# A two-layer gated cross-attention kernel: the row of softmax maxima moves to partition 0, the denominators to mid-step, four key transfers from ScalarE to GpSimd

**Profiler page.** One profiled execution on the slowest core, in us unless ns is written; L12 is line 12 of the kernel. 1 busy time (PEld: TensorE's weight loads), 2 busy tenths in 40 slices (PEclk: granted clock), 3 DMA queues, 4 the chain that ended last, 5 costly groups with the idle time before them and its releaser, 6 DMA issues.

```text
span 375.7 us, 8185 instructions
## 1 busy us (share of the span) xinstructions
PE 324.5 (86%) x3306; PEld 256.5 (68%) x3306; DVE 248.8 (66%) x459; ACT 215.6 (57%) x334; POOL 122.8 (33%) x126
## 2 busy tenths in 40 slices
PE   7785899999999999999899888899999588997235
PEld 7454788887878878778787677878766433765123
DVE  6488765669668576687676318679999623526895
ACT  2633465776657766676565555388766524543553
POOL 5878325419455161353200005316461100001100
PEclk9999699999999999999999999999999968999655
DMA  4496933957939659388492722320000000000000
GB/s 135 151 233 172 168 104 104 234 131 159 214 124 212 143 147 215 100 195 190 121 214 67 259 109 106 131 94 0 1 0 2 0 0 0 2 3 3 0 0 24
DMA packets 14809, 40.08 MB, mean 107 GB/s; under 512 B 3546, under 2 KB 7770, under 8 KB 14772
## 3 DMA queue, kind: packets, MB, share of 16 engines
q1 hardware_dynamic: 13156, 35.16, 36.2%
q0 software_dynamic: 1136, 3.23, 3.8%
q10 hardware_dynamic: 480, 1.18, 1.1%
HBM read 18.13 MB, written 0.23 MB: 49 GB/s over the span
## 4 chain that ended last, share of the span: by engine, by line
PE 57%; DVE 25%; ACT 8%; issue 6%; DMA 2%; ACTq 1%; POOL 1%; SPq 0%; DVEq 0%
PE bank L457 9%; PE bank L384 8%; PE banks L436 8%; DVE rowmax L1228 6%; PE bank L371 5%; PE bank L360 4%; PE banks L746 4%; DVE recip L1196 3%; DMA ctx_nat<-ctx_in 2%; PE bank L861 2%; DVE h_lo L1307 2%; PE bank L466 2%; PE bank L325 2%; ACT probs L970 1%; DVE o_all L1198 1%
## 5 line engine op out<-in xcount | busy, mean ns | idle before, releaser
L1228 DVE TENSOR_REDUCE rowmax<-bank 128x1 f32<-128x500 f32 x168 | 108.5, 675 | 38.5 <-PE bank L457 37.1
L970 ACT ACTIVATE probs<-banks 125x896 f32<-125x896 f32 x96 | 86.3, 916 | 41.9 <-PE bank L384 20.9
L457 PE MATMUL bank<-k_hi,qd_hi 128*128 128x500 f32 x168 | 70.7, 458 | 10.0 <-DVE rowmax L1228 8.1
L436 PE MATMUL banks<-q_st,k_st 97*125 97x224 f32 x384 | 60.4, 288 | 1.6 <-ACT probs L970 1.4
L436 PEld LDWEIGHTS banks<-q_st,k_st 97*125 97x125 f32 x384 | 53.5, 193 | 8.3 <-ACT probs L970 4.3
L457 PEld LDWEIGHTS bank<-k_hi,qd_hi 128*128 128x128 f32 x168 | 30.3, 193 | 24.1 <-issue 13.6
L384 PE MATMUL bank<-probs,v_aug 125*18 125x112 f32 x1536 | 41.5, 260 | 1.3 <-ACT probs L970 1.3
L384 PEld LDWEIGHTS bank<-probs,v_aug 125*18 125x18 f32 x1536 | 35.4, 98 | 8.1 <-ACT probs L970 5.0
L1554 POOL CAST k_hi<-k_f 128x500 fp32r<-128x500 f32 x21 | 12.6, 600 | 84.8 <-ACT k_f L899 84.8
L1614 POOL TENSOR_TENSOR w_lo<-w_sb,w_hi 128x512 fp32r<-128x512 f32 x16 | 22.2, 1398 | 29.6 <-DVE w_hi L1265 29.2
L1543 POOL TENSOR_TENSOR k_lo<-k_f,k_hi 128x500 fp32r<-128x500 f32 x24 | 30.0, 1251 | 4.1 <-ACT k_f L899 1.0
(11 more groups left out here) (253 smaller groups left out, 572.2 us busy)
## 6 DMA issues: line engine op xcount, KB each, us to landing
k_st<-k_hi SPq DMA_DIRECT2D x64, 187.5 KB, 5.9
ctx_nat<-ctx_in SPq DMA_DIRECT2D x9, 750.0 KB
k_st<-k_lo SPq DMA_DIRECT2D x28, 187.5 KB, 7.3
ctx<-ctx_in SPq DMA_DIRECT2D x6, 750.0 KB
w_sb<-w_in POOLq DMA_DIRECT2D x4, 512.0 KB, 11.5
q_st<-qd_hi SPq DMA_DIRECT2D x64, 28.0 KB, 3.2
late<-late_in POOLq DMA_DIRECT2D x1, 861.5 KB, 9.8
q_st<-qd_lo SPq DMA_DIRECT2D x28, 28.0 KB, 3.5
```

The source lines that it names most:

```text
L436: last = mm(bank[2 * (t % 2) + g // 2][0:KT, GC * (g % 2):GC * (g % 2) + GC], k_st[0:97, par, g, KT * t:KT * t + KT], q_st[0:97, par, GC * ...
L457: mm(bank[SBANK + u % 2][:, 0:CH], qd_hi[:, o, 128 * c:128 * c + 128], k_hi[:, o, CH * m:CH * m + CH], start=True, stop=True).then_inc(sem ...
L970: A(probs[0:KT, (NT * b + t) % RING, :].rearrange("p (a c) -> p a c", a=2), ps_all[0:KT, 2 * (t % 2):2 * (t % 2) + 2, 0:2 * GC], ACT.Exp). ...
L1228: V.tensor_reduce(rowmax[:, NCH * c + m:NCH * c + m + 1], bank[SBANK + u % 2][:, 0:CH], AX.X, ALU.max)\
```

**Timings so far.**

| | before |
|---|---|
| median of three runs | 376.4 us |
| profiled execution, its own time | 377.49 us |
| its span in the profile | 375.7 us |
| TensorE matmuls busy | 324.5 us (86%) |
| VectorE busy | 248.8 us (66%) |
| ScalarE busy | 215.6 us (57%) |
| GpSimd busy | 122.8 us (33%) |
| granted TensorE clock, mean | 0.945 of full speed |
| one middle step of the first attention (reciprocal to reciprocal in the chain) | 24.35 us (84.94 to 109.29) |

**Computes.**

```
q = split_heads(layernorm(x) @ Wq + bq)          # 8 x 16 heads x 56 x 8
k = split_heads(ctx @ Wk + bk)                   # 8 x 16 heads x 1500 x 8
v = split_heads(ctx @ Wv + bv)
attn = softmax(q @ k.T / sqrt(8))                # over 1500 keys
x = x + tanh(g_xattn[0]) * (merge_heads(attn @ v) @ Wo + bo)
x = x + tanh(g_ffn[0]) * moe(layernorm(x))       # 8 experts, one chosen per token
x = x + tanh(g_xattn[1]) * one_head_attention(ctx, layernorm(x))
x = x + tanh(g_ffn[1]) * bit_linear_conv_ffn(x)
```

**Patch.** Four things are changed together. The row of maxima moves from partition 96 to partition 0 of the stacks, the three blocks move up by one partition, and the seven products that make the row have one column of weights, where they had that column broadcast to 128. The denominators of batch b-1 are summed after product 12 of the 21 instead of at the end of the step, and normalised by VectorE between reductions 12 and 13; from product 13 on the two banks swap their turns. GpSimd issues the transfers of batch 0's low keys (a semaphore of their own counts them) and writes the ones of the second stack later, behind the first diagonals of step 0. In the opening, the transposes of the last three token tiles and their query product stand further back in the order of TensorE and ScalarE, and the first row product one place further forward.

```diff
+        NORM_AT = 13
+        def row_bank(b, u):
+            return SBANK + (u + (b >= 0 and u >= NORM_AT)) % 2
...
-                            sp.dma_start(k_st[32 * blk:32 * blk + 32, o, g, :].bitcast(fp32),
+                            sp.dma_start(k_st[1 + 32 * blk:33 + 32 * blk, o, g, :].bitcast(fp32),
...
# row_chunks (TensorE)
                         wait(pe, sem("row_placed_v"), b + 1)
-                        wait(pe, sem("recip_done"), b - 1)
+                    if b >= 0 and u == NORM_AT:
+                        pe.wait_ge(sem("row_done"), SROWS * (b + 1) + u)
+                    if u == NORM_AT + 1:
+                        wait(pe, sem("recip_done"), b)
...
-                    mm(bank[SBANK + u % 2][:, 0:CH], qd_hi[:, o, 128 * c:128 * c + 128],
+                    mm(bank[row_bank(b, u)][:, 0:CH], qd_hi[:, o, 128 * c:128 * c + 128],
# spread_maxima (TensorE)
-                    ins = mm(bank[SBANK + c // 4][:, 128 * (c % 4):128 * (c % 4) + 128], negmax[:, c:c + 1].to_broadcast([128, 128]),
-                             ident_r[:, :], start=True, stop=True)
+                    ins = mm(bank[SBANK + c // 4][0:1, 128 * (c % 4):128 * (c % 4) + 128], negmax[:, c:c + 1], ident_r[:, :],
+                             start=True, stop=True)
# opening (TensorE)
+                row_chunks(-1, 0, 1)
                 keys_product(0, 1, bank[0])
-                row_chunks(-1, 0, 2)
+                row_chunks(-1, 1, 2)
...
-                tokens_transposed(1)
-                queries(1)
                 row_chunks(-1, 4, 6)
...
                     if kind == "K":
                         if j == 0:
+                            tokens_transposed(1)
...
                     if kind == "V":
                         if j == 0:
+                            queries(1)
# body (TensorE)
                 row_chunks(b, 12, 13)
+                if b > 0:
+                    pe.wait_ge(sem("row_done"), SROWS * (b + 1) + 12)
+                    denominators(b - 1, bank[5])
                 values(b, 0, 4)
...
                 K(b, 2)
-                if b > 0:
-                    pe.wait_ge(sem("row_placed_v"), b + 2)
-                    denominators(b - 1, bank[5])
# opening (ScalarE)
-                        if j == 1:
-                            act.wait_ge(*k_part("lo", 0, NCH - 1))
-                            for g in range(QG):
-                                act.dma_start(k_st[64:96, 0, g, :].bitcast(fp32), k_lo[32 * g:32 * g + 32, 0, :].bitcast(fp32))\
-                                    .then_inc(sem("k_stacked0"), 16)
# steps (VectorE)
-                row_maxima(b, 0, SROWS)
+                row_maxima(b, 0, NORM_AT)
+                if b > 0:
+                    normalise(b - 1, bank[5])
+                row_maxima(b, NORM_AT, SROWS)
                 batch_maxima(b)
                 copy_maxima(b)
-                if b > 0:
-                    normalise(b - 1, bank[5])
# GpSimd
+            pool.wait_ge(*k_part("lo", 0, NCH - 1))
+            for g in range(QG):
+                pool.dma_start(k_st[65:97, 0, g, :].bitcast(fp32), k_lo[32 * g:32 * g + 32, 0, :].bitcast(fp32))\
+                    .then_inc(sem("k_first_lo"), 16)
             diagonal(1, 0)
             diagonal(1, 1)
             key_parts(1)
-            pool.wait_ge(*k_part("lo", 1, NCH - 1))
-            G.memset(k_st[96:97, 1, :, :].bitcast(fp32).rearrange("p g k -> p (g k)"), 1.0).then_inc(sem("k_ones_high"), 1)
-            pool.wait_ge(sem("k_ones_high"), 2)
             for b in range(NB - 2):
                 diagonal(b + 2, 0)
                 diagonal(b + 2, 1)
+                if b == 0:
+                    G.memset(k_st[0:1, 1, :, :].bitcast(fp32).rearrange("p g k -> p (g k)"), 1.0).then_inc(sem("k_ones_high"), 1)
+                    pool.wait_ge(sem("k_ones_high"), 2)
```

More of the change, by code:

```diff
@@ L228, in q_count, with k_count @@
             return 16 * 12 * (b // 2 + 1) - (0 if b % 2 else 16 * 12)
+        def k_count(b):
+            return 16 * 12 * (b // 2 + 1) - (0 if b % 2 else 16 * 4)
         def act_rounds(n):
@@ L274, in body @@
                         for blk, part in enumerate((qd_hi, qd_lo, qd_hi)):
-                            sp.dma_start(q_st[32 * blk:32 * blk + 32, o, GC * g:GC * g + GC].bitcast(fp32),
+                            sp.dma_start(q_st[1 + 32 * blk:33 + 32 * blk, o, GC * g:GC * g + GC].bitcast(fp32),
                                          part[32 * g:32 * g + 32, o, GC * g:GC * g + GC].bitcast(fp32))\
@@ L284, in _ @@
                 for blk in (0, 2):
-                    sp.dma_start(q_st[32 * blk:32 * blk + 32, 0, GC * g:GC * g + GC].bitcast(fp32),
+                    sp.dma_start(q_st[1 + 32 * blk:33 + 32 * blk, 0, GC * g:GC * g + GC].bitcast(fp32),
                                  qd_hi[32 * g:32 * g + 32, 0, GC * g:GC * g + GC].bitcast(fp32)).then_inc(sem("q_first_hi"), 16)
@@ L289, in _ @@
                 for blk in range(2):
-                    sp.dma_start(k_st[32 * blk:32 * blk + 32, 0, g, :].bitcast(fp32),
+                    sp.dma_start(k_st[1 + 32 * blk:33 + 32 * blk, 0, g, :].bitcast(fp32),
                                  k_hi[32 * g:32 * g + 32, 0, :].bitcast(fp32)).then_inc(sem("k_stacked0"), 16)
@@ L303, in _ @@
             for o in range(2):
-                sp.wait_ge(sem(f"k_stacked{o}"), 16 * 12 * NB // 2)
+                sp.wait_ge(sem(f"k_stacked{o}"), k_count(NB - 2 + o))
             sp.wait_ge(sem("row_mm"), SROWS * NB)
@@ L425, in scores @@
                         pe.wait_ge(sem("q_first_lo"), 16 * 4)
+                        pe.wait_ge(sem("k_first_lo"), 16 * 4)
                         pe.wait_ge(sem("k_f_done"), 2 * NCH)
@@ L429, in scores @@
                         pe.wait_ge(sem("k_ones_high"), 2)
-                    pe.wait_ge(sem(f"k_stacked{par}"), 16 * 12 * (b // 2 + 1))
+                    pe.wait_ge(sem(f"k_stacked{par}"), k_count(b))
                     wait(pe, sem(f"q_stacked{par}"), q_count(b))
@@ L935, in opening @@
                         evac_T(n, j, bank[at])
-                        if j == 1:
-                            act.wait_ge(*k_part("lo", 0, NCH - 1))
-                            for g in range(QG):
-                                act.dma_start(k_st[64:96, 0, g, :].bitcast(fp32), k_lo[32 * g:32 * g + 32, 0, :].bitcast(fp32))\
-                                    .then_inc(sem("k_stacked0"), 16)
                     if kind == "K":
+                        if j == 0:
+                            tokens_transposed(1)
                         act.wait_ge(sem("k_mm"), NCH + j + 1)
@@ L947, in copy_maxima @@
                 act.wait_ge(sem("max_row_a"), b + 2)
-                A(q_st[96:97, (b + 1) % 2, 0:512], bank[SBANK][96:97, :], ACT.Copy).then_inc(sem("row_placed_a"), 1)
+                A(q_st[0:1, (b + 1) % 2, 0:512], bank[SBANK][0:1, :], ACT.Copy).then_inc(sem("row_placed_a"), 1)
             def T(b, j):
@@ L957, in K @@
                     if j == 0:
-                        act.wait_ge(sem(f"k_stacked{b % 2}"), 16 * 12 * (b // 2 + 1))
+                        act.wait_ge(sem(f"k_stacked{b % 2}"), k_count(b))
+                        if b == 0:
+                            act.wait_ge(sem("k_first_lo"), 16 * 4)
                     evac_K(b + 2, j, bank[MBANK])
@@ L1172, in _ @@
             V.memset(v_aug[:, :, :, :, DEN + 1].rearrange("p a t g -> p (a t) g"), 0.0).then_inc(sem("v_const"), 1)
-            V.memset(k_st[96:97, 0, 0:2, :].bitcast(fp32).rearrange("p g k -> p (g k)"), 1.0).then_inc(sem("k_ones_low"), 1)
+            V.memset(k_st[0:1, 0, 0:2, :].bitcast(fp32).rearrange("p g k -> p (g k)"), 1.0).then_inc(sem("k_ones_low"), 1)
             dve.wait_ge(sem("x_loaded"), 16)
@@ L1227, in row_maxima @@
                     c, m = row_block(b, u)
-                    V.tensor_reduce(rowmax[:, NCH * c + m:NCH * c + m + 1], bank[SBANK + u % 2][:, 0:CH], AX.X, ALU.max)\
+                    V.tensor_reduce(rowmax[:, NCH * c + m:NCH * c + m + 1], bank[row_bank(b, u)][:, 0:CH], AX.X, ALU.max)\
                         .then_inc(sem("row_done"), 1)
@@ L1237, in copy_maxima @@
                 dve.wait_ge(sem("max_row_v"), b + 2)
-                V.tensor_copy(q_st[96:97, (b + 1) % 2, 512:HQ], bank[SBANK + 1][96:97, 0:HQ - 512]).then_inc(sem("row_placed_v"), 1)
+                V.tensor_copy(q_st[0:1, (b + 1) % 2, 512:HQ], bank[SBANK + 1][0:1, 0:HQ - 512]).then_inc(sem("row_placed_v"), 1)
             queries(0)
@@ L1516, in _ @@
             pool.wait_ge(sem("magic"), 1)
-            G.memset(k_st[96:97, 0, 2:4, :].bitcast(fp32).rearrange("p g k -> p (g k)"), 1.0).then_inc(sem("k_ones_high"), 1)
+            G.memset(k_st[0:1, 0, 2:4, :].bitcast(fp32).rearrange("p g k -> p (g k)"), 1.0).then_inc(sem("k_ones_high"), 1)
             pool.wait_ge(sem("k_ones_high"), 1)
@@ L1551, in key_parts @@
                     if j == 0 and b >= 0:
-                        pool.wait_ge(sem(f"k_stacked{b % 2}"), 16 * 12 * (b // 2 + 1))
```

(9 more changed lines are left out.)

**Estimate beforehand.** VectorE's reductions were taken to pace the opening, TensorE steps 1 to 6. Gains of 3 us (opening), 5 (step 0), 5 (six steps) and 0.8 (spreading) sum to 13.8, kept at 12.5: 364 us, between 359.5 and 369.

**Outcome.** Change in run time: -1.2%.

The kernel takes 372.93 us after the change (median of 20 executions, 368.71 to 375.44) and 376.39 us before it (20 executions, 373.26 to 377.49). The ratio is 0.9884, with a 95% interval of 0.9862 to 0.9906; the slow executions are left out of it, six of the 20 after the change and among them the profiled one. So it is faster by about 1.2%, some 4 us, where 364 us had been forecast. The profiled execution took 374.26 us, its span is 372.1 us. The execution profiled before the change, 377.49 us, was the slowest of its 20; the two spans differ by 3.6 us, the medians by 3.5.

A forecast was written before the change was run, and what follows sets the result against it.

The forecast's parts named there:

- the cast of 4.30 us: Head of step 0: VectorE's cast of 336 columns, held by GpSimd's fill; 3 us for it plus 2 for the clock.
- the transfers of the stacks: Reserve because these have little slack in a shorter step: the summed gain of 13.8 us was kept at 12.5.
- both waits of the opening: VectorE's reductions wait 1.81 us for TensorE, more after ScalarE's 4.99 us issuing low keys; both leave the path: 3 us.
- the spreading products: Seven products, 1.00 us, should halve in each step; the opening's and step 0's add 0.8 us.
- summing the denominators in mid-step: Steps 1 to 6: 0.8 us gained at the head, about 0.5 us lost to denominators and a wait in mid-step.

**Why the prediction was wrong.**

The main cause of what was measured: the largest gain forecast, at the head of step 0 (the first of the attention's eight steps), did not come, because TensorE, no longer held there by VectorE's cast, stood 3.90 us for the load of batch 2's context instead. What was gained in steps 1 to 6 came mostly from the seven one-column products. With those products alone put back to 128 columns the kernel took 375.37 us instead of 372.93, and steps 1 to 6 took 2.5 us more, of the 2.9 us that the change gained there. With the two context loads of the opening cut to a twelfth of their size the changed kernel took 366.71 us, and step 0 took 20.73 us instead of 27.43.

- **That the cast of 4.30 us held step 0, and that its removal was worth 5 us with the clock: this step failed.** The mechanism was right: the cast fell to 0.34 us and TensorE went on at 33.84 us instead of 38.75. But it then stood 3.90 us for batch 2's context, which landed at 38.82 us, and the granted clock fell to 0.54 behind that stand as it had behind the old one. Step 0 shortened by 0.25 us. With GpSimd's fill of ones put back alone, so that the cast took 5.08 us again, the time was the same, 372.35 us. With batch 2's load cut, batch 3's load moved back whole, and the fill put back, TensorE waited for no load and yet stood 5.64 us behind the cast: step 0 took 27.77 us, 7.0 more than with both loads cut, and the time was 370.65 us. Either wait alone is enough to keep step 0 at 27 us. The prediction read who was waited for last in the kernel before and did not ask when the next operand would arrive. It kept back 1.3 us for the transfers of the stacks, and the context's load did not appear in it. In the kernel before the transposes of batch 2 ran at 40.56 us without a wait, so its waits did not show the load. Its trace does hold the landing: the last update of the load's semaphore stands at 36.23 us, 1.3 us later than the 34.96 us at which the changed kernel was ready for it. So the load was close behind already, but not at the same moment as the end of the old stand, 38.75 us; the rest of the new stand is that the load landed 2.6 us later in the changed kernel, though it was issued only 0.17 us later (23.83 against 23.66 us). In the five traced executions of variants with this load whole and in its place it landed between 35.67 and 39.34 us. Whether the change itself puts the load off stays open.
- **That both waits of the opening leave the path, for 3 us: failed.** ScalarE's 4.99 us of issuing were gone, GpSimd issued the same transfers in 1.95 us. Yet the reductions ended 0.39 us earlier only (29.79 us; in the eight traced variants of the changed kernel they ended between 29.07 and 30.14 us). In the place of the old gap of 1.81 us stood one of 1.18 us, in which TensorE had no context of batch 1 before 16.88 us, and smaller ones followed each pair of products. The granted clock of 0.59 between 18 and 22 us in that execution is not the reason: in the execution with the fill put back it was 1.00 there, and the opening ended at 29.78 us against 29.79. Which of the remaining waits sets the opening's length was not tried.
- **That the spreading products would halve: right.** 1.00 to 0.58 us for the seven, and nearly all of the 0.42 us reached the step (24.17 us with 128 columns, 23.77 with one). The load of one column took a median of 82 ns where that of 128 took 190. The Trainium skill (TensorE: Matmul & The Clock Gate, section LDWEIGHTS) says that the load goes with the number of columns and not of rows; the trace agrees in direction, but one column still costs nearly half of 128 in its records, where the section's formula would leave almost nothing; the measurement decides.
- **That summing the denominators in mid-step gives 0.8 us at the head of a step and costs 0.5 us in the middle: right in kind, mis-sized.** Step 1 of the kernel before has no reciprocal at its head and took 23.50 us, the later ones 24.37, so the head cost 0.87 us. In the changed kernel step 1 took 23.75 us, 0.67 more than the 23.08 of the kernel with the denominators put back to the end of the step; that is the cost in mid-step. But the head's gain exists in five steps and the cost in six: net 0.4 us over the attention, where the sum had counted six gains of 0.3 us.
- **The total.** Forecast were 3 us in the opening, 5 in step 0, 5 in steps 1 to 6, and 0.8 for the spreading in the first two; the profile shows 0.4, 0.25 and 2.9. Of the 8.9 us missing in its 12.5, the head of step 0 is the largest part, and the kernel with the cut loads, at 366.71 us, lies inside the range of 359.5 to 369 that had been given; it moves 1.4 MB less, so this tells where the missing time was and does not make the forecast right.

That the fill of ones and the cast exclude each other is shown in four kernels (casts of 4.30, 4.33, 5.08 and 5.29 us, each ending 0.2 us after a fill of 5.1 us; mostly 0.34 us apart from it, and once 1.19 us, ending 0.2 us after an operation of GpSimd's on the key parts). The Trainium skill (SBUF — State Buffer, section Who interferes with whom) says that VectorE's copies and casts in their fast modes and GpSimd's accesses take one pair of ports in turn, the second waiting for the whole instruction. The trace agrees, and it also agrees that reductions are not held: in the kernel with cut loads ten of them took 6.53 us, 0.65 each, from 32.38 us on, while the fill ran from 35.40.

**What to carry to other kernels.**

When a long wait is to be removed, look for the operand that is needed next and ask when it lands, not only whether anyone waits for it now: behind a stand of 4.9 us a load can hide that lands shortly before the stand ends, and in the changed kernel it need not land when it did before. Cutting the suspected transfer down, without moving anything else, measures what it withholds; moving it up in its queue may only hand the wait to the transfers that it overtook. A part of a change that gains nothing may still be half of a gain: here the fill and the load had to leave the path together.

**What the runs showed that had not been expected.**

- A load of 750 KB, issued half a microsecond ahead of eight key transfers, put off the first scores by 8.65 us (32.47 to 41.12), while the DMA engines were busy 0.95 of the time and more from 18 to 30 us in that kernel.
- The landing of one and the same load differed between executions of one kernel, and where it made a stand of 2.54 us, step 0 was 4.4 us longer (26.03 against 21.60 us); the granted clock was 0.50 from 38 to 42 us, behind that stand. The changed kernel's executions spread over 6.7 us.
- Cutting 1.4 MB of loads from the opening gave 6.2 us, by the medians, where the whole change had given 3.5.
